# Top-k attention: the softmax sum taken over the sixteen selected scores on VectorE and applied by GpSimd before the transposes

### Which function is being tuned?

```python
# B, L, C = 4, 1024, 256; context of 64 rows; H = 16 heads of D = 16; TOPK = 16
def _topk_cross_attn(h, ctx, w_q, b_q, w_kv, b_kv, w_co, b_co):
    q = (h @ w_q + b_q).reshape(B, L, H, D)
    kv = (ctx @ w_kv + b_kv).reshape(B, Lc, 2, H, D)
    k, v = kv[:, :, 0], kv[:, :, 1]
    scores = jnp.einsum('bqhd,bkhd->bhqk', q, k) / jnp.sqrt(D)
    top_s, top_i = jax.lax.top_k(scores, TOPK)
    attn = jax.nn.softmax(top_s, axis=-1)
    v_bh = jnp.transpose(v, (0, 2, 1, 3))
    vg = jnp.take_along_axis(v_bh[:, :, None, :, :], top_i[..., None], axis=3)
    o = jnp.einsum('bhqk,bhqkd->bqhd', attn, vg).reshape(B, L, C)
    return o @ w_co + b_co
```

### Which lines change?

For the top-k layer (layer 2) the products with the mask of heads, the logarithm and exponential on the sums and the quotient on VectorE are gone. The exponential is taken over the 1024 differences and, in the same instruction, over the differences of the sixteen selected scores; VectorE sums those sixteen for each head, inverts the sum and masks the exponentials as before; GpSimd multiplies the masked exponentials by the inverse, and then TensorE may transpose them. ScalarE copies the product with the values out of PSUM. The last attention (layer 4) keeps the old way. The places of some instructions in the engines' orders move.

```diff
     def values(layer, n, chunks=range(KC)):
         for k in chunks:
-            yield ("D", layer, n, k)
+            if layer == 4:
+                yield ("D", layer, n, k)
             yield ("O", layer, n, k)
...
+        eS = exps[:, 0:H * LC].rearrange("p (h n) -> p h n", h=H)
+        eS_top = exps[:, H * LC:].rearrange("p (h n) -> p h n", h=H)
...
@@ GpSimd @@
             def subtract_max(n, t):
                 pool.wait_ge(s_top8, n * W + t + 1)
-                if n + t:
-                    pool.wait_ge(s_prob, n * W + t)
-                nc.gpsimd.tensor_tensor(eS[:], S[:, t, :].rearrange("p (h n) -> p h n", h=H),
+                nc.gpsimd.tensor_tensor(eS, S[:, t, :].rearrange("p (h n) -> p h n", h=H),
                                         top[:, :, 0:1].to_broadcast([P, H, LC]), ALU.subtract).then_inc(s_dif, 1)
+
+            def subtract_max_top(n, t):
+                pool.wait_ge(s_top16, n * W + t + 1)
+                nc.gpsimd.tensor_tensor(eS_top, top[:], top[:, :, 0:1].to_broadcast([P, H, TOPK]), ALU.subtract).then_inc(s_dif, 1)
+
+            def normalise_probs(n, t):
+                pool.wait_ge(s_sum, n * W + t + 1)
+                pool.wait_ge(s_masked, n * W + t + 1)
+                Sh = S[:, t, :].rearrange("p (h n) -> p h n", h=H)
+                nc.gpsimd.tensor_tensor(Sh, Sh, topk_sum[:].unsqueeze(2).to_broadcast([P, H, LC]), ALU.mult).then_inc(s_prob, 1)
...
+                normalise_probs(c, 0)
                 subtract_max(c, 1)
+                subtract_max_top(c, 1)
+                normalise_probs(c, 1)
                 subtract_max(c, 2)
+                subtract_max_top(c, 2)
                 layer_rstd(4, b)
                 add_bias(4, b)
+                normalise_probs(c, 2)
                 subtract_max(c, 3)
                 if a % BLKS:
                     gate_weight(2, batch)
+                subtract_max_top(c, 3)
+                normalise_probs(c, 3)
...
@@ ScalarE @@
             def topk_exp(n, t):
-                act.wait_ge(s_dif, n * W + t + 1)
-                nc.scalar.activation(eS[:], eS[:], ACT.Exp, scale=SCORE_SCALE).then_inc(s_exp, 1)
+                act.wait_ge(s_dif, 2 * (n * W + t + 1))
+                nc.scalar.activation(exps[:], exps[:], ACT.Exp, scale=SCORE_SCALE).then_inc(s_exp, 1)
...
+            def take_cross(n, chunks=range(KC)):
+                for k in chunks:
+                    key = ("O", 2, n, k)
+                    filled_wait(act, key)
+                    drain(nc.scalar.activation(oT[:, k, :], ps(key), ACT.Copy), key)
...
                     take_probs(b)
-                    cross_denominator(2, b)
+                    take_cross(b)
...
                 for j in range(J):
                     silu(b, j)
-                    if j == 3:
+                    if j == 4:
                         exp_tables()
                         topk_exp(c, 1)
                 exp_tables()
...
                 last_query(b)
-                topk_exp(c, 3)
                 self_denominator(a, 1)
                 window(a, 3)
                 self_denominator(a, 2)
                 last_exps(b)
                 cross_denominator(4, b)
+                topk_exp(c, 3)
                 self_denominator(a, 3)
...
@@ VectorE, topk, step 4 @@
                     if s == 4:
-                        dve.wait_ge(s_exp, n * W + t + 1)
-                        nc.vector.scalar_tensor_tensor(Sh, left[:], REPLACED, eS[:], ALU.is_equal, ALU.mult).then_inc(s_prob, 1)
+                        dve.wait_ge(s_exp, at + 1)
+                        if at:
+                            dve.wait_ge(s_prob, at)
+                        own.step(nc.vector.tensor_reduce(topk_sum[:], eS_top, AX_X, ALU.add))
+                        own.wait()
+                        nc.vector.reciprocal(topk_sum[:], topk_sum[:]).then_inc(s_sum, 1)
+                        nc.vector.scalar_tensor_tensor(Sh, left[:], REPLACED, eS, ALU.is_equal, ALU.mult).then_inc(s_masked, 1)
                         continue
...
                 if a > 2:
-                    cross_divide(2, b)
                     first_moments(a)
...
-                topk(c, 3, (3, 4))
+                topk(c, 3, (3,))
                 cross_divide(4, b)
+                topk(c, 3, (4,))
                 window_divide(a, 3)
...
@@ TensorE, values @@
-                    key = ("D", layer, n, k)
-                    fill_wait(pe, key)
-                    for p in range(4):
-                        i = mm(ps(key)[32 * p:32 * p + 32, :], pair_mask[:], pT[:, 4 * k + p, :], True, True)
-                    fill(i, key)
+                    if layer == 4:
+                        key = ("D", layer, n, k)
+                        fill_wait(pe, key)
+                        for p in range(4):
+                            i = mm(ps(key)[32 * p:32 * p + 32, :], pair_mask[:], pT[:, 4 * k + p, :], True, True)
+                        fill(i, key)
```

More of the change, by code:

```diff
@@ L344, in build @@
         left = sb("left", [P, H, LC])
-        eS = sb("eS", [P, H, LC])
+        exps = sb("exps", [P, H * (LC + TOPK)])
+        topk_sum = sb("topk_sum", [P, H])
         kbd0 = sb("kbd0", [P, KC, P])
@@ L383, in build @@
         m1_in = cols(arena, 8192, KC, 2 * HID)
-        w_ss = [cols(left[:].rearrange("p h n -> p (h n)"), 0, KC, 2 * C), cols(eS[:].rearrange("p h n -> p (h n)"), 0, KC, 2 * C)]
+        w_ss = [cols(left[:].rearrange("p h n -> p (h n)"), 0, KC, 2 * C), cols(exps, 0, KC, 2 * C)]
         w_kv = [cols(arena, 8192, KC, 2 * C), cols(oT[:].rearrange("p k n -> p (k n)"), 0, KC, 2 * C)]
@@ L441, in build @@
         s_dif = sem("max_subtracted")
+        s_top16, s_sum = sem("top16_done"), sem("topk_sums_inverted")
+        s_masked = sem("topk_exps_masked")
         s_exp = sem("topk_exp_done")
@@ L703, in _ @@
             layer_rstd(2, 0)
+            subtract_max_top(0, 0)
             add_bias(2, 0)
             gate_weight(1, 0)
+            normalise_probs(0, 0)
+            subtract_max(0, 1)
             add_bias(1, 1)
-            subtract_max(0, 1)
+            subtract_max_top(0, 1)
+            normalise_probs(0, 1)
             for i in range(2 * KC):
@@ L712, in _ @@
                 nc.gpsimd.tensor_tensor(m1_low[:, k, part], m1_in[:, k, part], w_m1[:, k, part], ALU.subtract).then_inc(s_m1_split, 1)
+            subtract_max(0, 2)
             gate_weight(2, 0)
-            subtract_max(0, 2)
+            subtract_max_top(0, 2)
+            normalise_probs(0, 2)
             subtract_max(0, 3)
             layer_rstd(2, 1)
+            subtract_max_top(0, 3)
+            normalise_probs(0, 3)
             layer_rstd(1, 2)
@@ L725, in _ @@
                 layer_rstd(3, b)
+                if a == 2:
+                    subtract_max_top(c, 0)
                 add_bias(3, b)
@@ L730, in _ @@
                 add_bias(2, c)
+                if a > 2:
+                    subtract_max_top(c, 0)
                 if a % BLKS:
@@ L956, in second @@
             def second():
-                topk_exp(0, 0)
                 act.wait_ge(s_mod1, 2)
@@ L960, in second @@
                 first_middle_in(1)
+                topk_exp(0, 0)
                 early_keys(1)
@@ L979, in second @@
                 self_denominator(1, 3)
-                topk_exp(0, 3)
                 act.wait_ge(s_m1_split, 2 * KC)
@@ L983, in second @@
                 modulated(2, 1)
+                topk_exp(0, 3)
                 query(1)
@@ L1001, in full @@
                     take_scores(c)
-                    cross_denominator(2, b)
+                    take_cross(b)
                     front_in(a)
+                    project_qk(a)
                     topk_exp(c, 0)
-                    project_qk(a)
                     modulated_and_rounded(b)
@@ L1073, in last @@
                 modulated(2, c)
-                cross_denominator(2, b, (0,))
+                take_cross(b, (0,))
                 query(c)
                 take_scores(c, (0,))
-                cross_denominator(2, b, (1,))
+                take_cross(b, (1,))
                 take_scores(c, (1,))
@@ L1088, in last @@
                 take_probs(c, range(W - 1))
+                modulated(4, b)
                 topk_exp(c, 3)
-                modulated(4, b)
                 last_query(b)
                 take_probs(c, (W - 1,))
-                cross_denominator(2, c)
+                take_cross(c)
                 last_exps(b)
@@ L1223, in topk @@
             def topk(n, t, steps):
-                Sh = S[:, t, :].rearrange("p (h n) -> p h n", h=H)
+                Sh, at = S[:, t, :].rearrange("p (h n) -> p h n", h=H), n * W + t
                 for s in steps:
@@ L1229, in topk @@
                     elif s == 1:
-                        dve.wait_ge(s_top8, n * W + t + 1)
+                        dve.wait_ge(s_top8, at + 1)
+                    elif s == 3:
+                        dve.wait_ge(s_top16, at + 1)
                     else:
@@ L1245, in topk @@
```

(5 more changed lines are left out.)

### What did one profiled run look like?

One profiled execution on the slowest core, in us unless ns is written; L12 is line 12 of the kernel. 1 busy time (PEld: TensorE's weight loads), 2 busy tenths in 40 slices (PEclk: granted clock), 3 DMA queues, 4 the chain that ended last, 5 costly groups with the idle time before them and its releaser, 6 DMA issues.

```text
span 993.2 us, 22268 instructions
## 1 busy us (share of the span) xinstructions
PE 899.6 (91%) x8160; PEld 652.8 (66%) x8160; DVE 755.2 (76%) x3952; ACT 480.2 (48%) x807; POOL 223.9 (23%) x169
## 2 busy tenths in 40 slices
PE   5978888998999899998999899998999987988997
PEld 3755656775678656775678665875668654774674
DVE  3669899897699866997589867998589865995423
ACT  3356554336462556527363556526463545534413
POOL 1226324020140405020140404111141302220101
PEclk9999998999999999999999999999999999898999
DMA  8304020000100120000100111000100100000000
GB/s 312 91 23 165 3 68 21 5 2 2 59 1 1 56 59 24 11 2 2 59 2 1 55 41 43 12 2 2 44 17 1 55 23 12 1 1 1 22 1 22
DMA packets 28651, 32.82 MB, mean 33 GB/s; under 512 B 4176, under 2 KB 25600, under 8 KB 28288
## 3 DMA queue, kind: packets, MB, share of 16 engines
q1 hardware_dynamic: 28544, 31.41, 9.9%
HBM read 25.05 MB, written 6.36 MB: 32 GB/s over the span
## 4 chain that ended last, share of the span: by engine, by line
PE 64%; DVE 23%; ACT 8%; issue 4%; DMA 1%; POOL 0%; SPq 0%; ACTq 0%; POOLq 0%
PE bank L1541 60%; DVE left L1243 6%; DVE negm L1206 5%; DVE top L1241 4%; PE bank L1743 2%; ACT hT L773 2%; PE bank L1559 2%; DVE negm L1268 2%; ACT arena L884 1%; DVE x L1180 1%; DVE stats L1122 1%; DVE xh L1134 1%; ACT arena L827 1%; DVE arena L1235 1%; DMA w_m<-in_w_ada 1%
## 5 line engine op out<-in xcount | busy, mean ns | idle before, releaser
L688 POOL TENSOR_TENSOR eS<-arena,top 128x1024 f32<-128x1024 f32 x32 | 62.0, 1939 | 276.3 <-DVE top L1241 276.3
L1541 PE MATMUL bank<-w_m,arena 128*128 128x256 f32 x512 | 112.6, 381 | 2.4 <-issue 2.4
L1541 PEld LDWEIGHTS bank<-w_m,arena 128*128 128x128 f32 x512 | 96.6, 190 | 16.8 <-issue 3.2
L1243 DVE MATCH_REPLACE8 left<-top,arena 128x64 f32<-128x64 f32 x512 | 99.8, 209 | 0.0
L1243 DVE MATCH_REPLACE8 left<-top,left 128x64 f32<-128x64 f32 x512 | 99.8, 208 | 0.0
L873 ACT ACTIVATE rden<-bank,chan 128x512 f32<-128x512 f32 x64 | 44.2, 690 | 106.5 <-PE bank L1541 106.4
L644 POOL TENSOR_SCALAR veps<-mv 128x4 f32<-128x4 f32 (+1 forms) x32 | 7.9, 247 | 366.2 <-DVE mv L1129 359.6
L827 ACT ACTIVATE arena<-bank 128x512 f32<-128x512 f32 x128 | 66.1, 602 | 46.3 <-PE bank L1541 46.3
L1206 DVE TENSOR_REDUCE negm<-bank 128x4 f32<-128x512 f32 x128 | 78.8, 681 | 12.5 <-PE bank L1541 11.7
L1241 DVE MAX8 top<-arena 128x8 f32<-128x64 f32 x512 | 67.7, 208 | 21.7 <-ACT arena L847 21.7
L1541 PE MATMUL bank<-qr,w_m 128*128 128x512 f32 x256 | 83.2, 406 | 0.2 <-ACT qr L783 0.2
(11 more groups left out here) (159 smaller groups left out, 1838.0 us busy)
## 6 DMA issues: line engine op xcount, KB each, us to landing
w_m<-in_w_m SPq DMA_DIRECT2D x4, 1024.0 KB, 5.8
xin<-in_x SPq DMA_DIRECT2D x4, 512.0 KB, 4.5
arena<-in_w_m SPq DMA_DIRECT2D x1, 2048.0 KB, 8.8
out<-x SPq DMA_DIRECT2D x4, 512.0 KB, 2.9
arena<-in_w_ada SPq DMA_DIRECT2D x1, 1536.0 KB, 10.4
gate<-gate_rows SPq DMA_DIRECT2D x12, 128.0 KB, 3.5
gated_bias<-gate_rows SPq DMA_DIRECT2D x12, 128.0 KB, 4.2
xin<-in_x SPq DMA_DIRECT2D x3, 384.0 KB, 3.1
```

What stands on the lines that cost most here:

```text
L688: nc.gpsimd.tensor_tensor(eS[:], S[:, t, :].rearrange("p (h n) -> p h n", h=H), top[:, :, 0:1].to_broadcast([P, H, LC]), ALU.subtract).the ...
L1243: i = nc.vector.match_replace(left[:, h, :], eight, scores, REPLACED)
L1541: return nc.tensor.matmul(dst, lhsT, rhs, start=start, stop=stop)
```

### How fast was the old version?

| what | before |
|---|---|
| median of three executions | 993.64 us |
| the profiled execution, its own time | 995.26 us |
| its span | 993.2 us |
| TensorE (PE) busy | 899.6 us, 91% |
| VectorE (DVE) busy | 755.2 us, 76% |
| ScalarE (ACT) busy | 480.2 us, 48% |
| GpSimd (POOL) busy | 223.9 us, 23% |
| chain of waits, by engine | PE 64%, DVE 23%, ACT 8%, issue 4%, DMA 1% |

### Faster or slower?

Faster: a run takes 1.0% less time than it did.

The kernel after takes 983.42 us (median of 4, 980.19 to 985.19) against 993.07 us (median of 4) for the kernel before beside it: a ratio of 0.9897, 95% interval 0.9864 to 0.9931. That is 9.7 us or 1.0% faster. The profiled execution took 985.19 us with a span of 983.3 us, 9.9 us less than the 993.2 us of before.

A forecast was written before the change was run, and what follows sets the result against it. The prediction took TensorE to set the pace, busy for 91% of the span with 64% of the chain of waits. From 993.6 us it took 15 gained (11 and 4) and added 5 lost (3 and 2): 984 us, range 977 to 991.

The forecast's parts named there:

- The largest term: Top-k layer's projection follows the transposes directly, at about 487.1 instead of 489.35 us: 2.2 us for each of five blocks, 11 us.
- the products: Mask products on TensorE, two chunks of 0.86 us, 1.7 us a block, 13.8 us in all, all removed.
- GpSimd's product with the inverse sums: Added work on GpSimd, 1.9 us a tile, expected mostly beside the path.
- the longer exponential: ScalarE's exponential, growing from 1.06 to about 1.3 us, expected mostly beside the path.
- the sum over 256 elements: Added on VectorE, about 0.35 us by half the 681 ns row, expected mostly beside the path.
- the second subtraction: Added on GpSimd, a quarter of the 1.9 us product, expected mostly beside the path.
- The fourth tile's product: On GpSimd, claimed to have some 3 us to spare before the next block's transposes.
- The term that failed: Third tile's exponential waits for the second eight maxima, ahead of the window's work on ScalarE: about 0.5 us a block, 3 us.
- the worst case: Later exponential delays the window by its full 5.7 us in six blocks: 34 us lost, 1013 us; chance of slower 0.08.
- the hold by VectorE: TensorE is held until VectorE's residual ends at 439.5 us anyway, so the later exponential loses only about 0.5 us a block.
- the opening: First two blocks, where VectorE is the fuller engine: 2 us more lost.
- the three blocks outside the row of five: Blocks with other work between values and projection, expected to give 4 us together.

### Why was the prediction right, and which of its terms were off?

The forecast was 984 us with a range of 977 to 991; measured were 983.42 us. The largest term held by the mechanism that the forecast named; that the total came out within 1 us is in part luck, since three smaller terms were off and cancelled.

*The main cause.* A step of the main loop fell from 112.80 to 110.50 us, because in front of the projection of the top-k layer both the mask products on TensorE and the inverse and quotient behind them are gone. The forecast was 2.2 us for each of five steps: the projection was to follow the transposes at once. The trace has it 7.05 us behind the first transpose in place of 9.27, which is 2.22. With the mask products alone put back on TensorE the kernel took 994.04 us, in steps of 112.21. With the chain of two ScalarE instructions and a VectorE product alone put back, and no mask products, it took 993.1 us, in steps of 112.22; TensorE then stood for 1.48 us in front of the projection until the second quotient had ended. With the old arithmetic in the new order it took 992.81 us, in steps of 112.8. So each half of the change alone is worth 0.6 us a step, which the time of the whole kernel doesn't show (a ratio to before of 1.0022 and 0.999, both intervals with 1 in them), and both together 2.3. The forecast priced the products at 1.7 us of the 2.2, which leaves 0.5 for the rest, as if the products taken away alone would have given 1.7. The sum was right because the change took both.

*What stands beside the path.* GpSimd's product with the inverse sums was priced at 1.9 us a tile (1.92 measured), the longer exponential at 1.3 us (1.27), the sum over 256 elements at 0.35 us (0.42, and 0.25 for the inverse), the second subtraction at a quarter of the first, 0.48 us (0.62: a quarter of the elements cost more than a quarter of the time). That they lie beside the path in the main loop was right: with the product cut to one column in 64, steps stayed at 110.5 us. The fourth tile's product ended at 474.82 us (472.92 + 1.90) in front of transposes at 477.94, a slack of 3.1 us where some 3 were forecast.

*The term that failed.* The third tile's exponential, which now waits for the second eight maxima and stands in front of the window's copies on ScalarE, was charged with 0.5 us a block, 3 us in all, and 34 us in the worst case. It cost nothing. The "window" here is the self-attention of the next block, whose transposed maxima ScalarE copies (`mTs`). In one step, timeline of the kernel before:

```profile
543.73 1.06 ACT L840 ACTIVATE eS<-eS 128x1024 f32<-128x1024 f32 x1 [8.46 <-POOL eS L688]
...
549.93 0.27 PE L1610 MATMUL bank<-ident,negm 128*128 128x128 f32 x1
...
550.24 0.28 ACT L823 ACTIVATE mTs<-bank 128x128 fp32r<-128x128 f32 x1 [5.45 <-PE bank L1610]
...
550.91 0.76 PE L1541 MATMUL bank<-mTs,head_rows 32*128 32x128 f32 x16
...
552.55 1.17 PE L1541 MATMUL bank<-qk,q_by_parity 32*128 32x128 f32 x32 [0.88 <-DVE x L1180]
```

and of the kernel after:

```profile
544.75 1.27 ACT L881 ACTIVATE exps<-exps 128x1280 f32<-128x1280 f32 x1 [13.91 <-POOL exps L697]
545.49 0.27 PE L1662 MATMUL bank<-ident,negm 128*128 128x128 f32 x1
...
545.93 0.26 ACT L864 ACTIVATE mTs<-bank 128x128 fp32r<-128x128 f32 x1
...
546.47 0.76 PE L1593 MATMUL bank<-mTs,head_rows 32*128 32x128 f32 x16
...
548.11 1.17 PE L1593 MATMUL bank<-qk,q_by_parity 32*128 32x128 f32 x32 [0.88 <-DVE x L1227]
```

Before, ScalarE stood idle for 5.45 us between the exponential and the window's copy. After, the exponential ends 0.5 us behind the window's transpose instead of 5.1 us ahead of it: it did come 5.7 us later against the window, and used up just this idle time. The copy stands 0.44 us behind the transpose where it was 0.31, but TensorE's product with it (`mTs`, `head_rows`) starts 0.98 us behind the transpose in both, and the products behind that wait the same 0.88 us for VectorE's residual in both. So the delay was gone before the hold by VectorE, on which the forecast counted, came into it: ScalarE's idle time, which the forecast hadn't read, took it up.

*Opening and closing.* The forecast charged the opening with 2 us and let the three blocks outside the row of five give 4. Measured, 2.45 us were lost up to the third step of the main loop. Of these 2.2 lie ahead of the first transposes of the probabilities (125.58 us before, 127.80 after), and some 1.3 of them go with the clock: between 95 and 111 us the clock granted to TensorE was 0.57 after and 0.79 before, and with the chain put back, GpSimd's product in full, it was 0.79 and the first transposes stood at 126.50. The remaining 0.9 us, presumably the sums on VectorE, were not isolated. The stretch from the first transposes to the third step took 127.96 us after and 127.73 before. With GpSimd's product cut to one column in 64 it takes 126.69: the product costs 1.3 us there, in front of the first block's fourth tile, because a VectorE product beside it took 1.96 us instead of 0.69 and TensorE waits for VectorE next. Why the rest of this stretch is 1.0 us shorter than before isn't shown, since the old arithmetic in the new order alone took 126.36 us there.

The closing step gave 3.0 us. Of these 1.2 lie ahead of the last block's transposes (69.26 us before, 68.03 after) and aren't shown to be the removed work's, since the kernel with the old arithmetic in the new order took 68.06 us there, at a granted clock of 0.95 where it was 0.93 before. The other 1.7 us lie behind these transposes (105.46 us before, 103.71 after). So the forecast's 4 us for these blocks and its 2 us of loss, 2 us of gain together, came out as 0.55.

*The missing term.* In three of the five steps after, TensorE was at a lowered clock for some 3 us, and these steps took 1.1 us more than the others; before, it was one step. The five steps gave 9.4 us where 5 times 2.30 would be 11.5. No term stood for those 2.1 us, and with the 1.4 us missing from the opening and closing they made up for the 3 us charged wrongly to the exponential and for the 0.5 us by which 5 times 2.30 exceeds the forecast's 11: the forecast added up to 11 + 4 - 3 - 2 = 10 us, the traces to 9.4 + 3.0 - 2.45 = 9.9.

### What carries over to other kernels?

Where two branches end in front of the same instruction, price the change by both: undo each alone on paper and see where the instruction would start. Here the products alone held the projection until 8.77 us behind the first transpose and the quotient alone until 8.70, so that removing either was worth 0.6 us a step and removing both 2.3. Before charging an instruction that comes later in front of others, read the idle time of its engine there: here 5.45 us of it took up a delay of 5.7 us. And look at a pipelined kernel's opening by itself: GpSimd's product, free in the loop, cost 1.3 us there.

### What did the runs show of the hardware that was not expected?

*The clock.* In two of the faster steps TensorE's clock fell to the lower level just behind the waits for the residual and the maxima (0.88 and 0.57 us), and stayed there for some 3 us. In the step shown here they ended at 548.11 and 550.11 us. Stretches of 2 us of the kernel after, with the busy time of PE, PEld, DVE, ACT and POOL, the granted clock, DMA share and GB/s:

```profile
548.00:550.00 2.00, 1.43 (x33) 1.15 (x33) 1.75 (x8) 1.59 (x4) 0.77 (x2) 1.00 1.02 363
550.00:552.00 2.00, 1.89 (x28) 1.92 (x29) 2.00 (x5) 0.00 (x0) 0.49 (x1) 0.63 0.62 201
552.00:554.00 2.00, 2.00 (x44) 2.00 (x40) 1.05 (x4) 1.47 (x4) 0.87 (x1) 0.51 0.03 8
554.00:556.00 2.00, 2.00 (x56) 1.34 (x52) 1.77 (x3) 0.59 (x2) 1.50 (x1) 1.00 0.01 4
```

A level of 0.5 is 1.2 GHz, 1.00 is 2.4 GHz. The same instructions with the same waits ran at the full clock in the steps before and after that one. In the traces of the two kernels with steps of 110.5 us (after, and with GpSimd's product cut to one column in 64) three of five steps each had such a fall, in the other four traces none or one. Over the executions the mean granted clock was 0.974 to 0.979 after and 0.978 to 0.984 in the 25 of the kernel before. Whether the shorter step brings the falls on is open; with one trace of each kernel it can't be told.

*VectorE behind GpSimd.* In the opening of the kernel after, the VectorE product of `w_last` with the mask, issued while GpSimd's product ran (141.50 to 143.40 us), took 1.96 us; with GpSimd's product cut to 0.23 us the same instruction took 0.69 us. The Trainium skill, page "SBUF — State Buffer", section "Summary: rules for kernel authors", says that where a VectorE instruction has two inputs in SBUF while one of GpSimd reads SBUF, the one issued second is held until the first is done. The trace agrees: the instruction ended 0.5 us behind GpSimd's. TensorE's next products waited for VectorE last, so that GpSimd's product cost 1.3 us in the opening. In the main loop it didn't show on the masking product, whose median was 1.16 us after and 1.22 us before: all that took longer than 1.4 us, two before (3.29 and 2.70 us) and one after (1.91 us), ran in the opening.
